# Layer 0's relation one-hot: from two copies on 128 partitions to one on 64

## The chip, the cores and the metric

The kernel runs on one core of one Trainium2 chip. The metric is the device time of the whole program in microseconds (us), the median of several runs. Engines are called PE (TensorE), PEld (its weight loads), DVE (VectorE), ACT (ScalarE), POOL (GpSimd) and SP (SyncE, which here only issues DMAs).

## The reference

Two graph attention layers run over 3125 nodes of 256 features and 50,000 edges sorted by destination. Only layer 0 looks up a relation. What matters of it:

```python
rel = rel_w[edge_relations]            # edge_relations: 50000 numbers of 0 to 63; rel_w 64 x 64
mod_k = K[src] + 0.2 * rel[:, None, :]
scores = jnp.einsum('ehd,ehd->eh', Q[dst], mod_k) / D ** 0.5
seg_max = jax.ops.segment_max(scores, dst, num_segments=N)
ex = jnp.exp(scores - seg_max[dst])
denom = jax.ops.segment_sum(ex, dst, num_segments=N)
w = ex / denom[dst]
agg = jax.ops.segment_sum(w[:, :, None] * V[src], dst, num_segments=N)
```

Layer 1 does the same kind of attention with 6 edge types whose keys and values are projected ahead, so its edges add no relation.

## The kernel before

The program is a row of phases with a barrier between them: `order_phase`, `setup_phase`, `rank_phase`, `project_phase`, `edge_phase` of layer 0, a merge, outputs and projections, then `edge_phase` of layer 1, a merge and the output.

`setup_phase` cuts the edges into `STEPS` = 220 steps of `EW` = 256 edges. It writes step data to `g.meta` in HBM: for each step a row of 256 local destinations (0 to 124) and a row of 256 relations, in bf16. There are two copies of it, `g.meta[0]` with the relation as it is and `g.meta[1]` with `NREL` = 64 added to it. Four DVE operations (L558 to L561) fill the tile `metab`, and two DMAs (L480) store it.

`edge_phase` takes one step after another as a software pipeline that is written out by hand, with no loop on the chip. In slot k each engine does its part of the steps k, k-1, k-2 and so on. The parts that matter:

- POOL gathers the keys and values of step j (two indirect DMAs of 256 KB, L1174) into a ring `kv` of 22 steps. It waits for the ring's place by `sum_ready`.
- SP loads step data for a pair of steps (L1192) into the ring `meta` of three pairs, broadcast over partitions. In layer 0 the lower 64 partitions get copy 0 and the upper 64 copy 1, 1024 values each. Layer 1 needs the destinations alone, and one DMA brings 512 values to all 128 partitions. SP also loads flags (L1200) and stores `sums` (L1225) and `stat` (L1215, L1220), all in one queue.
- DVE compares `meta` with the partition's number (L1365), which makes the one-hot `hot` of a pair. In layer 0, `hot` of the upper 256 columns is the relation one-hot: on partitions 0 to 63 for r, and once more on 64 to 127, since copy 1 holds r + 64.
- PE, `relation(j)`: the one-hot, as stationary operand, picks rows of the relation table into `psR`. The table in f32 is held as a sum of three bf16 parts, `relp[:, 0..2]`. `rel` stacks part 0 over part 1 on 128 partitions, so for each half f one matmul of 128 rows adds parts 0 and 1 (L1276) and one of 64 rows adds part 2 (L1277). It waits for `hot_ready` and for `key_ready` of step j-2.
- PE, `look_up(j)`: six matmuls with the destination one-hot (125 rows) pick the queries into `psQ` (L1287). It waits for `prod_ready` of step j-2. Later in the same slot come four matmuls that sum step k-17 into `psA` (L1328).
- DVE adds `psR` to the keys (`add_relation`, L1373), builds the one-hot of the sum (L1400), multiplies by `psQ` (`multiply`, L1383), adds `psA` to the accumulator (L1409) and reduces (L1388). Every 11 steps form a batch with a softmax chain over DVE, PE and ACT.
- ACT scales the values (L1236) and copies the ends of `psA` (L1255).

Ahead of the slots, DVE clears the accumulator (L1335), sets a column of `kv` (L1337), scales and splits the relation table (L1340 to L1346) and raises `start_ready`, for which PE waits. SP and POOL start without waiting for it.

Of the kernel before, what the change touches and what calls it, by code (L numbers as in the profile page):

```python
# [4 lines left out]
FP = mybir.dt.float32  # L5
BF = mybir.dt.bfloat16
I32 = mybir.dt.int32
ALU = mybir.AluOpType
# [8 lines left out]
DK = D // H  # L17
NR = 6
NREL = 64
# [4 lines left out]
EW = 256  # L24
NROW = -(-E // EW)
STEPS = NROW + NT - 1
Q = STEPS // 2
# [71 lines left out]
class Persistent:  # L99


    def __init__(self, ctx, nc):
# [20 lines left out]
        self.meta = dram("meta", [2, STEPS, 2 * EW], BF)  # L123
# [265 lines left out]
def setup_phase(nc, g, x):  # L389

    with ExitStack() as ctx:
# [7 lines left out]
        start = sb("start", [NT, 1], FP)  # L399
# [12 lines left out]
        metab = sb("metab", [Q, 2, 4, EW], BF)  # L412
# [61 lines left out]
        def _(sp):  # L474
# [4 lines left out]
            for a in range(2):  # L479
                sp.dma_start(g.meta[a].rearrange("(q b) w -> q b w", b=2),  # L480
                             metab[:, :, 2 * a:2 * a + 2, :].rearrange("q b a e -> q b (a e)")).then_inc(meta_stored, 16)
# [7 lines left out]
            sp.wait_ge(meta_stored, 16 * 6)  # L489
# [28 lines left out]
        def _(dve):  # L518
# [40 lines left out]
            t.done(nc.vector.tensor_copy(metab[:, :, 2, :], dloc[:, :, :]))  # L559
            t.done(nc.vector.tensor_scalar(metab[:, :, 3, :], EF[:, 2, :, :], float(NREL), None, ALU.add))  # L560
# [515 lines left out]
HOTP = 2  # L1076
DRAIN = STEPS + SCORE - WEIGH
HOTA = 3
METAR = 3
# [15 lines left out]
def edge_phase(nc, g, layer, table, rel_w):  # L1095

    L = f"g{layer}_"
    with ExitStack() as ctx:
# [20 lines left out]
        relf = sb("relf", [2 * NREL, DK], FP) if layer == 0 else None  # L1119
        relp = sb("relp", [2 * NREL, 3, DK], BF) if layer == 0 else None  # L1120
        rel = sb("rel", [2 * NREL, DK], BF) if layer == 0 else None
# [60 lines left out]
        def _(sp):  # L1182
            if layer == 0:
                for n in range(2):
                    sp.dma_start(relf[n * NREL:(n + 1) * NREL, :], rel_w).then_inc(rel_loaded, 16)

            def load_meta(p):
                if p >= METAR:
                    sp.wait_ge(hot_ready, p - METAR + 1)
                for a in range(2 if layer == 0 else 1):  # L1190
                    rows = slice(a * 64, a * 64 + 64) if layer == 0 else slice(0, 128)
                    sp.dma_start(meta[rows, p % METAR, :, :],  # L1192
                                 g.meta[a, 2 * p:2 * p + 2, 0:MW].partition_broadcast(rows.stop - rows.start)) \
                        .then_inc(meta_loaded[p % METAR], 16)
# [7 lines left out]

            for p in range(METAR):
                load_meta(p)
# [53 lines left out]
        def _(pe):  # L1258
# [10 lines left out]
            def relation(j):  # L1269
                pe.wait_ge(hot_ready, j // 2 + 1)  # L1270
                if j >= 2:
                    pe.wait_ge(key_ready, j - 1)
                for f in range(2):
                    cols = slice(EW + f * 128, EW + f * 128 + 128)
                    out = psR[j % 2][:, f * DK:(f + 1) * DK]
                    nc.tensor.matmul(out, hot[:, (j // 2) % HOTP, j % 2, cols], rel[:, :], start=True, stop=False)  # L1276
                    ins = nc.tensor.matmul(out, hot[0:NREL, (j // 2) % HOTP, j % 2, cols], relp[0:NREL, 2, :],  # L1277
                                           start=False, stop=True)
                ins.then_inc(relation_ready, 1)
# [53 lines left out]
        def _(dve):  # L1333
            t = Tally(dve, dve_own)
            t.done(nc.vector.memset(flat(g.acc_ends[:, :, :]), 0.0))  # L1335
            if layer == 0:
                t.done(nc.vector.memset(kv[:, :, :, 2 * D:2 * D + 1], 1.0))  # L1337
            if layer == 0:
                dve.wait_ge(rel_loaded, 32)
# [5 lines left out]
                t.done(nc.vector.tensor_copy(rel[0:NREL, :], relp[0:NREL, 0, :]))  # L1345
                t.done(nc.vector.tensor_copy(rel[NREL:2 * NREL, :], relp[NREL:2 * NREL, 1, :]))  # L1346
# [11 lines left out]
            def one_hot(j):  # L1358
# [3 lines left out]
                dve.wait_ge(meta_loaded[p % METAR], (32 if layer == 0 else 16) * (p // METAR + 1))  # L1362
# [1186 lines left out]
```

## Time and profile before

| | us |
|---|---|
| median of 3 runs (2950.2 to 2954.39) | 2950.74 |
| the profiled execution | 2947.49 |
| its span, first to last instruction | 2945.6 |
| edge phase of layer 0 in it | about 225 to 1000 |
| edge phase of layer 1 in it | about 1986 to 2700 |

The profile shows one execution. The stages differ in what limits them: over the whole span PE is busy 56%, DVE 58%, ACT 42% and POOL 48%, while in the edge phases some engines are busy over 90%. So each part of the change has to be read in its own stage.

### The profile page before, as it was taken

To read this page: it belongs to the slowest core of one execution; us is meant where nothing else is said; L and a number is where in the kernel's file an instruction comes from. 1 tells how busy PE (TensorE), PEld (TensorE's weight loads), DVE (VectorE), ACT (ScalarE), POOL (GpSimd) and SP (SyncE) were. 2 spreads that over 40 slices of the span, in tenths; PEclk is the share of its full clock that TensorE was granted. 3 is DMA by queue.
4 is the path that set the end of the run, shared out by engine and by line. 5 is a ranking of instruction groups with operands and counts; after the bars stand their busy time and mean duration, and the time that the engine had idled before them with its cause. 6 is when DMAs were issued, how large, how long until landed. Compare 5 with 4: busy or idle time off the path is not lost. (4 is left out here: it accounts for less than half of the span.)

```text
span 2945.6 us, 34462 instructions
## 1 busy us (share of the span) xinstructions
PE 1656.4 (56%) x7665; PEld 1060.0 (36%) x7665; DVE 1697.2 (58%) x3752; ACT 1231.0 (42%) x4349; POOL 1399.8 (48%) x1506
## 2 busy tenths in 40 slices
PE   0281877777777523131120699912776777675285
PEld 0140555555555312010010355501544445443253
DVE  4652999999999815410000233333877788787165
ACT  0130577777777601100000122200787778886021
POOL 0036366666666236477777000005566666661134
PEclk9995689889999856565555799965789888887587
DMA  3136599898999322310000122235788788883311
GB/s 96 48 107 184 116 211 212 198 205 202 206 204 206 60 71 80 117 32 0 21 1 21 63 122 121 121 112 175 168 198 207 199 190 197 201 205 60 97 61 35
DMA packets 207968, 377.74 MB, mean 128 GB/s; under 512 B 52845, under 2 KB 129596, under 8 KB 204527
## 3 DMA queue, kind: packets, MB, share of 16 engines
q0 software_dynamic: 83936, 233.00, 34.9%
q1 hardware_dynamic: 117564, 136.19, 15.3%
q10 hardware_dynamic: 6280, 6.41, 0.7%
q8 instruction: 72, 1.18, 0.2%
q14 instruction: 116, 0.95, 0.2%
HBM read 310.87 MB, written 65.41 MB: 128 GB/s over the span
## 5 line engine op out<-in xcount | busy, mean ns | idle before, releaser
L1174 POOL DMA_INDIRECT g_kv<-kv,idx x880 | 862.3, 980 | 569.5 <-PE g_psA L1328 230.5
L1236 ACT ACTIVATE g_kv<-g_kv,g_W 128x64 f32<-128x64 f32 x3408 | 864.5, 334 | 139.5 <-DVE g_W L1461 84.4
L1287 PE MATMUL g_psQ<-Qs,g_hot 125*128 x2640 | 443.2, 311 | 286.0 <-issue 207.6
L1328 PE MATMUL g_psA<-g_kv,g_hota 128*127 128x257 f32 x1760 | 535.5, 433 | 38.9 <-issue 21.8
L144 POOL DMA_INDIRECT moved<-word_cols,to_cols x392 | 388.1, 990 | 151.0 <-issue 121.2
L1287 PEld LDWEIGHTS g_psQ<-Qs,g_hot 125*128 125x128 bf16 x2640 | 258.8, 107 | 428.6 <-issue 363.5
L1383 DVE TENSOR_TENSOR g_kv<-g_kv,g_psQ 128x512 f32<-128x512 f32 x440 | 299.0, 680 | 174.9 <-remote 146.5
L1328 PEld LDWEIGHTS g_psA<-g_kv,g_hota 128*127 128x127 f32 x1760 | 342.0, 216 | 110.2 <-issue 51.2
L1388 DVE TENSOR_REDUCE g_S<-g_kv 128x8 f32<-128x512 f32 x440 | 298.3, 678 | 1.1
L2040 PE MATMUL t_psR<-t_R,t_kvT 64*125 64x384 f32 x400 | 100.2, 549 | 283.7 <-issue 203.1
L2095 DVE SCALAR_TENSOR_TENSOR t_hm<-type_row,t_psH 128x250 f32<-128x250 bf16 x75 | 26.6, 411 | 396.7 <-DMA g_kv<-kv,idx 239.2
L2054 PE MATMUL t_psM<-t_W,t_hm 128*125 128x384 f32 x600 | 218.5, 515 | 7.7 <-issue 7.7
L2144 ACT COPY t_qkv<-t_psM 125x384 f32<-125x384 f32 x50 | 21.5, 482 | 464.0 <-DMA g_kv<-kv,idx 293.8
L1255 ACT COPY g_ends<-g_psA 31x257 f32<-31x257 f32 x440 | 160.9, 366 | 114.8 <-PE g_psA L1328 53.4
L1409 DVE TENSOR_TENSOR acc<-acc,g_psA 127x257 f32 x440 | 181.8, 413 | 24.7 <-ACT g_ends L1255 11.9
L1400 DVE TENSOR_TENSOR g_hota<-iota,ecol 128x254 f32<-128x254 f32 x440 | 182.5, 415 | 5.2 <-PE g_psA L1328 3.6
L1373 DVE TENSOR_TENSOR g_kv<-g_kv,g_psR 128x512 f32<-128x512 f32 x220 | 148.7, 676 | 24.2 <-remote 17.9
L2040 PEld LDWEIGHTS t_psR<-t_R,t_kvT 64*125 64x125 f32 x400 | 39.9, 195 | 334.3 <-issue 222.9
L786 POOL DMA_INDIRECT y_word<-moved,rowi x2 | 2.1, 1033 | 326.2 <-ACTq L736 325.9
L2054 PEld LDWEIGHTS t_psM<-t_W,t_hm 128*125 128x125 f32 x600 | 113.7, 196 | 89.4 <-issue 27.0
L1276 PE MATMUL g_psR<-g_rel,g_hot 128*128 128x64 bf16 x440 | 91.0, 207 | 56.4 <-issue 36.9
L2105 DVE COPY acc<-t_psR 125x384 f32<-125x384 f32 x100 | 54.5, 556 | 103.5 <-DMA g_kv<-kv,idx 69.8
(336 smaller groups left out, 1817.7 us busy)
## 6 DMA issues: line engine op xcount, KB each, us to landing
g_meta<-meta SPq DMA_DIRECT2D x330, 128.0 KB
kv<-acc SPq DMA_DIRECT2D x25, 1500.0 KB
g_kv<-kv,idx POOLq DMA_INDIRECT x880
sums<-g_ends SPq DMA_DIRECT2D x440, 2.0 KB
moved<-word_cols,to_cols POOLq DMA_INDIRECT x392
kv<-p_qkv SPq DMA_DIRECT2D x25, 250.0 KB
joint<-y_zero SPq DMA_DIRECT2D x1, 3137.2 KB
f_joint<-joint ACTq DMA_DIRECT2D x5, 627.4 KB
```

The costliest lines, as they stand in the source:

```text
L144: nc.gpsimd.indirect_dma_start(out=self.words.rearrange("r (e o) -> (r e) o", o=1), out_offset=bass.IndirectOffsetOnAxis(ap=self.to_cols[: ...
L1174: nc.gpsimd.indirect_dma_start(out=kv[:, j % KVRING, f, 0:2 * D], out_offset=None, in_=table[0:rows_in, :], in_offset=bass.IndirectOffsetO ...
L1236: ins = nc.scalar.activation(rows, rows, ACT.Copy, scale=W[:, (j // G) % 2, f, h, j % G:j % G + 1])
L1255: nc.scalar.copy(ends[96:PE_ROWS, j % ENDR, :], psA[j % SUMS][96:PE_ROWS, 0:SUMW]).then_inc(ends_ready, 1)
L1287: ins = nc.tensor.matmul(psQ[j % 2][:, f * D:(f + 1) * D], hot[0:P, (j // 2) % HOTP, j % 2, f * 128:f * 128 + 128], Q2[:, bass.ds(t * (3 * ...
L1328: ins = nc.tensor.matmul(psA[j % SUMS][0:PE_ROWS, 0:SUMW], hota[:, j % HOTA, f, :], kv[:, j % KVRING, f, D:D + SUMW], start=(f == 0), stop ...
L1373: nc.vector.tensor_tensor(keys, keys, r.unsqueeze(2).to_broadcast([128, 2, H, DK]), ALU.add) \
L1383: nc.vector.tensor_tensor(keys, keys, psQ[j % 2][:, :].rearrange("p (f d) -> p f d", f=2), ALU.mult) \
L1388: nc.vector.reduce_sum(S[:, (j // G) % 2, :, :, j % G], by_head(key_part(j)), axis=AX.X) \
L1400: nc.vector.tensor_tensor(hota[:, j % HOTA, :, :], g.iota[:, :].unsqueeze(1).to_broadcast([128, 2, PE_ROWS]), g.ecol[:, j, :].unsqueeze(2) ...
L1409: nc.vector.tensor_tensor(acc2[:, bass.ds(base, SUMW)], acc2[:, bass.ds(base, SUMW)], psA[j % SUMS][0:PE_ROWS, 0:SUMW], ALU.add).then_inc( ...
L2054: ins = nc.tensor.matmul(psM[b][0:P, 0:HALF], hm[:, k % 2, n, c * P:(c + 1) * P], Wt[:, c, n, cols], start=False, stop=(n == NTY - 1 and c ...
```

## The change

The second copy of the step data goes. `setup_phase` drops two DVE operations and one DMA. In `edge_phase` the relation one-hot stays on partitions 0 to 63 alone, and `relation(j)` becomes three matmuls of 64 rows for each half, one for each bf16 part; `rel` and the DVE copies into it go, and the table is loaded once. The upper 64 partitions get only the 256 destinations of each step in layer 0. Their relation columns are set to -1 once, by a new memset, so that `hot` is 0 there. For this the loads of step data wait on SP for `start_ready`, in both layers. In layer 1 the one load for a pair over 128 partitions becomes two of 64.

```diff
-        self.meta = dram("meta", [2, STEPS, 2 * EW], BF)
+        self.meta = dram("meta", [STEPS, 2 * EW], BF)
...
-            t.done(nc.vector.tensor_copy(metab[:, :, 2, :], dloc[:, :, :]))
-            t.done(nc.vector.tensor_scalar(metab[:, :, 3, :], EF[:, 2, :, :], float(NREL), None, ALU.add))
...
-                for n in range(2):
-                    sp.dma_start(relf[n * NREL:(n + 1) * NREL, :], rel_w).then_inc(rel_loaded, 16)
+                sp.dma_start(relf[:, :], rel_w).then_inc(rel_loaded, 16)
...
-                for a in range(2 if layer == 0 else 1):
-                    rows = slice(a * 64, a * 64 + 64) if layer == 0 else slice(0, 128)
-                    sp.dma_start(meta[rows, p % METAR, :, :],
-                                 g.meta[a, 2 * p:2 * p + 2, 0:MW].partition_broadcast(rows.stop - rows.start)) \
+                for a, width in ((0, MW), (1, EW)):
+                    rows = slice(a * 64, a * 64 + 64)
+                    sp.dma_start(meta[rows, p % METAR, :, 0:width],
+                                 g.meta[2 * p:2 * p + 2, 0:width].partition_broadcast(64)) \
...
+            sp.wait_ge(start_ready, 1)
             for p in range(METAR):
                 load_meta(p)
...
-                    nc.tensor.matmul(out, hot[:, (j // 2) % HOTP, j % 2, cols], rel[:, :], start=True, stop=False)
-                    ins = nc.tensor.matmul(out, hot[0:NREL, (j // 2) % HOTP, j % 2, cols], relp[0:NREL, 2, :],
-                                           start=False, stop=True)
+                    for n in range(3):
+                        ins = nc.tensor.matmul(out, hot[0:NREL, (j // 2) % HOTP, j % 2, cols], relp[:, n, :],
+                                               start=(n == 0), stop=(n == 2))
...
+                t.done(nc.vector.memset(meta[64:128, :, :, EW:2 * EW], -1.0))
...
-                t.done(nc.vector.tensor_copy(rel[0:NREL, :], relp[0:NREL, 0, :]))
-                t.done(nc.vector.tensor_copy(rel[NREL:2 * NREL, :], relp[NREL:2 * NREL, 1, :]))
```

On SP's queue, at the head of the edge phase of layer 0, before (in brackets what a row waits for; some names of semaphores are those of an earlier phase that used the same one):

```order
L1185 DMA g_relf<-in_L_gnn_rel_w_dram 64x64 x2
L1192 DMA g_meta<-meta 64x1024 x6
L1200 DMA g_fl<-flags 11x516 x4
L1192 DMA g_meta<-meta 64x1024 [waits g0_hot_ready]
L1192 DMA g_meta<-meta 64x1024
```

And at the same place now:

```order
L1180 DMA g_relf<-in_L_gnn_rel_w_dram 64x64
L1187 DMA g_meta<-meta 64x1024 [waits g0_start_ready]
L1187 DMA g_meta<-meta 64x2x256
L1187 DMA g_meta<-meta 64x1024
L1187 DMA g_meta<-meta 64x2x256
L1187 DMA g_meta<-meta 64x1024
L1187 DMA g_meta<-meta 64x2x256
L1195 DMA g_fl<-flags 11x516 x4
```

The first six loads and the flags behind them have moved behind DVE's `start_ready`, and every second load is of two pieces of 256 values.

On SP's queue at the head of the edge phase of layer 1, before:

```order
L1192 DMA g_meta<-meta 128x2x256 x3
L1200 DMA g_fl<-flags 11x516 x4
L1192 DMA g_meta<-meta 128x2x256 [waits g0_hot_ready] x7
L1215 DMA stat<-g_top 88x1x1 [waits g0_top_ready]
L1220 DMA stat<-g_total 88x1x1 [waits g0_total_ready]
```

And now:

```order
L1187 DMA g_meta<-meta 64x2x256 [waits g0_start_ready]
L1187 DMA g_meta<-meta 64x2x256 x5
L1195 DMA g_fl<-flags 11x516 x4
L1187 DMA g_meta<-meta 64x2x256 [waits g0_hot_ready]
L1187 DMA g_meta<-meta 64x2x256
L1187 DMA g_meta<-meta 64x2x256 [waits g0_hot_ready]
```

Each pair of steps has two loads in place of one, and the first of them waits for DVE.

On PE, one step of layer 0 (`relation` and `look_up`), before:

```order
L1276 MATMUL g_psR<-g_rel,g_hot 128x64 [waits g0_key_ready,g0_hot_ready]
L1277 MATMUL g_psR<-g_relp,g_hot 128x64
L1276 MATMUL g_psR<-g_rel,g_hot 128x64
L1277 MATMUL g_psR<-g_relp,g_hot 128x64
L1287 REGISTER_ALU [waits g0_prod_ready,g0_hot_ready]
```

And now:

```order
L1273 MATMUL g_psR<-g_relp,g_hot 128x64 [waits g0_key_ready,g0_hot_ready]
L1273 MATMUL g_psR<-g_relp,g_hot 128x64 x5
L1283 REGISTER_ALU [waits g0_prod_ready,g0_hot_ready]
L1283 REGISTER_ALU
L1283 ISA
```

Six matmuls stand where four stood, ahead of the same look-up and with the same waits.

## Rows read from the trace of the kernel before

**Rows 1.** Busy time by stretch: length, PE, PEld, DVE, ACT, POOL, PE clock, DMA, GB/s.

```profile
236.00:245.00 9.00, 5.73 (x30) 3.40 (x29) 2.75 (x4) 0.00 (x0) 6.63 (x8) 0.50 1.03 298
...
290.00:1000.00 710.00, 542.67 (x3113) 372.75 (x3114) 662.46 (x1345) 506.29 (x1899) 415.86 (x421) 0.89 0.85 188
...
2048.00:2700.00 652.00, 470.20 (x2266) 316.31 (x2266) 527.52 (x1160) 514.61 (x1930) 389.42 (x396) 0.85 0.80 183
```

**Rows 2.** Who waited for whom, DVE alone, 290 to 990: total us, times, longest.

```profile
DVE g_kv L1383 <- remote: 13.9, 12, 2.5
DVE g_kv L1383 <- PE g_psQ L1287: 9.5, 17, 1.0
```

**Rows 3.** First of the setup's two DVE operations that go (timeline: start, duration).

```profile
39.76 0.43 DVE L559 CAST metab<-dloc 110x512 bf16<-110x512 f32 x1
```

**Rows 4.** Start of layer 0's edge phase in order of time (start, duration; DVE and SP).

```profile
226.62 3.78 SPq L1192 DMA_DIRECT2D g_meta<-meta  x6
...
234.00 0.17 DVE L1345 COPY g_rel<-g_relp 64x64 bf16<-64x64 bf16 x1
234.21 0.35 DVE L1346 COPY g_rel<-g_relp 64x64 bf16<-64x64 bf16 x1
234.71 0.88 DVE L1365 TENSOR_SCALAR g_hot<-g_meta,part 128x1024 bf16<-128x1024 bf16 x2
...
290.92 0.69 DVE L1373 TENSOR_TENSOR g_kv<-g_kv,g_psR 128x512 f32<-128x512 f32 x1 [5.60 <-remote]
...
293.36 0.68 DVE L1373 TENSOR_TENSOR g_kv<-g_kv,g_psR 128x512 f32<-128x512 f32 x1
...
297.83 0.68 DVE L1373 TENSOR_TENSOR g_kv<-g_kv,g_psR 128x512 f32<-128x512 f32 x1
```

**Rows 5.** A memset of 2-byte values on DVE (line L804): duration min/median/max in ns.

```profile
L804 DVE MEMSET y_flagb<- x1: 273/273/273, 1948.4 to 1948.4; 110x258 uint32 x1
```

**Rows 6.** Start of layer 1's edge phase in order of time.

```profile
1986.37 1.56 SPq L1192 DMA_DIRECT2D g_meta<-meta  x3
...
1993.48 0.62 DVE L1365 TENSOR_SCALAR g_hot<-g_meta,part 128x512 bf16<-128x512 bf16 x2
...
2047.23 0.69 DVE L1383 TENSOR_TENSOR g_kv<-g_kv,g_psQ 128x512 f32<-128x512 f32 x1 [11.19 <-remote]
...
2048.82 0.68 DVE L1383 TENSOR_TENSOR g_kv<-g_kv,g_psQ 128x512 f32<-128x512 f32 x1
...
2051.71 0.68 DVE L1383 TENSOR_TENSOR g_kv<-g_kv,g_psQ 128x512 f32<-128x512 f32 x1
```

**Rows 7.** PE in order of time: relation matmuls of a slow and a fast step.

```profile
607.98 0.23 PE L1277 MATMUL g_psR<-g_relp,g_hot 64*128 64x64 bf16 x1
608.14 0.24 PE L1276 MATMUL g_psR<-g_rel,g_hot 128*128 128x64 bf16 x1
...
612.99 0.19 PE L1276 MATMUL g_psR<-g_rel,g_hot 128*128 128x64 bf16 x1
613.12 0.20 PE L1277 MATMUL g_psR<-g_relp,g_hot 64*128 64x64 bf16 x1
613.25 0.20 PE L1276 MATMUL g_psR<-g_rel,g_hot 128*128 128x64 bf16 x1
```

**Rows 8.** Who waited, all engines, 400 to 900: total us, times, longest.

```profile
PE g_psQ L1287 <- issue: 56.4, 85, 2.8
```

**Rows 9.** Queue q1, SP's DMAs: packets, MB, share of 16 engines; 400:900, then 2200:2600.

```profile
q1 hardware_dynamic: 16801, 20.98, 16.5%
...
q1 hardware_dynamic: 22083, 9.56, 9.6%
```

**Rows 10.** One group by shape, 400 to 900: busy us, mean ns, idle before.

```profile
L1373 DVE TENSOR_TENSOR g_kv<-g_kv,g_psR 128x512 f32<-128x512 f32 x153 | 103.4, 676 | 1.8 <-remote 1.4 <-PE g_psR L1277 0.3 <-issue 0.2
```

**Rows 11.** Who waited for whom, DVE alone, 2048 to 2680.

```profile
DVE g_hot L1365 <- issue: 10.4, 8, 1.8
...
DVE g_hot L1365 <- DMA g_meta<-meta: 2.1, 2, 1.2
```

More of the change, by code:

```diff
@@ L411, in setup_phase @@
         valid = sb("valid", [Q, 2, EW], FP)
-        metab = sb("metab", [Q, 2, 4, EW], BF)
+        metab = sb("metab", [Q, 2, 2, EW], BF)
         step_key = sb("step_key", [Q, 2, EW], FP)
@@ L478, in _ @@
             sp.wait_ge(meta_ready, 1)
-            for a in range(2):
-                sp.dma_start(g.meta[a].rearrange("(q b) w -> q b w", b=2),
-                             metab[:, :, 2 * a:2 * a + 2, :].rearrange("q b a e -> q b (a e)")).then_inc(meta_stored, 16)
+            sp.dma_start(g.meta.rearrange("(q b) w -> q b w", b=2), metab[:, :, :, :].rearrange("q b a e -> q b (a e)")) \
+                .then_inc(meta_stored, 16)
             sp.wait_ge(flags_ready, 1)
@@ L488, in _ @@
                 sp.dma_start(g.step_keys[n], rows[:, :, :].rearrange("q b e -> q (b e)")).then_inc(kept_stored, 16)
-            sp.wait_ge(meta_stored, 16 * 6)
+            sp.wait_ge(meta_stored, 16 * 5)
             sp.wait_ge(kept_stored, 16 * 2)
@@ L1118, in edge_phase @@
         ends = sb("ends", [128, ENDR, SUMW], FP)
-        relf = sb("relf", [2 * NREL, DK], FP) if layer == 0 else None
-        relp = sb("relp", [2 * NREL, 3, DK], BF) if layer == 0 else None
-        rel = sb("rel", [2 * NREL, DK], BF) if layer == 0 else None
+        relf = sb("relf", [NREL, DK], FP) if layer == 0 else None
+        relp = sb("relp", [NREL, 3, DK], BF) if layer == 0 else None
         psQ = [ctx.enter_context(nc.psum_tensor(f"{L}psQ{s}", [128, 512], FP)) for s in range(2)]
@@ L1337, in _ @@
                 t.done(nc.vector.memset(kv[:, :, :, 2 * D:2 * D + 1], 1.0))
+                t.done(nc.vector.memset(meta[64:128, :, :, EW:2 * EW], -1.0))
             if layer == 0:
-                dve.wait_ge(rel_loaded, 32)
+                dve.wait_ge(rel_loaded, 16)
                 t.done(nc.vector.tensor_scalar(relf[:, :], relf[:, :], 0.2, None, ALU.mult))
@@ L1361, in one_hot @@
                     return
-                dve.wait_ge(meta_loaded[p % METAR], (32 if layer == 0 else 16) * (p // METAR + 1))
+                dve.wait_ge(meta_loaded[p % METAR], 32 * (p // METAR + 1))
                 if p >= HOTP:
```

## The prediction

> **What bounds the kernel now.** I read the busy times by stretch first, since the change touches only the setup and the two edge phases. In layer 0's edge phase DVE is busy for 662.46 of 710 us, PE for 543, ACT for 506, POOL for 416, and the DMA engines for 0.85 of the stretch [rows 1]. So DVE sets the pace, and all that can be won there is its idle time, 710 - 662.46 = 47.5 us. In layer 1 no engine is full: DVE 527.5 of 652 us, ACT 514.6, DMA 0.80; the loop of gather, sums and a freed ring place sets the pace with pauses on all of them. Then the waits: where DVE is idle in layer 0. The largest entries stand before `multiply` (L1383): 13.9 us released by "remote", which is an event the profile can't name, and 9.5 us by PE's look-up [rows 2]. Last come the two starts in order of time [rows 4, 6] and PE's own order [rows 7]. What a DVE step costs (L1373, L1383, L1388, L1400, L1409) the change doesn't touch: L1365 still compares 128x1024 values. So it can act only through waits.
>
> **The change part by part.**
>
> *Setup.* Two DVE operations of 0.43 us go; they stand in a row of DVE work, each start 0.46 us after the last [rows 3]. Nothing else is late there, so the phase ends 2 x 0.46 = 0.9 us sooner. The store that goes with them is hidden beside the DVE work behind it. Term: -0.9 us.
>
> *DVE ahead of layer 0's slots.* L1345 and L1346 go: from 234.00 to the next operation at 234.71 that is 0.7 us [rows 4]. The new memset writes 3 x 2 x 256 = 1536 values of 2 bytes on each partition. L804 wrote 516 such values in 0.273 us [rows 5], so 1536 take at most three times that, 0.81 us, and some 0.1 us less if a part of it is fixed cost. Term: +0.1 us. The other operations on the table halve their partitions, not their columns: 0.
>
> *The wait of SP, layer 0.* The six first loads were issued at 226.62, under DVE's long clearing, and the first one-hot ran at 234.71 without idle time [rows 4]. Now they start when DVE is done, at about 234.8, and the first one-hot waits for a landing. Behind SP's wait are queued the other loads and the flags; DVE waits for them, and PE for DVE. No row shows how long a load takes to land while POOL's gathers fill the queues. What hides it: before, DVE was starved anyway. The row at 290.92 is the fourth L1373 of the stage, so only three steps got through in 56 us; there it waited 5.60 us more, and from there it ran without a pause [rows 4]. So the late start costs the steps that no longer fit before 290.92, each at the pace after it: from 293.36 to 297.83 are two steps, 2.24 us each. From below 0 steps, from above all three, 6.7 us. I take one step, since three steps in 56 us mean long waits between them, and a landing of some us makes DVE miss one of them at most: +2.2 us. DVE being the bound, it is not given back.
>
> *The same in layer 1.* Loads at 1986.37, one-hots at 1993.48, and the row at 2047.23 is the sixth multiply, so five steps through before it; then two steps from 2048.82 to 2051.71, 1.45 us each [rows 6]. From 0 to 5 x 1.45 = 7.2 us; I take one step: +1.5 us.
>
> *PE, relation.* Six matmuls for four. In a slow step a relation matmul follows the last after 0.16 us (607.98 to 608.14). In a fast one it is 0.13 us, behind one of 128 rows (612.99 to 613.12) as behind one of 64 (613.12 to 613.25) [rows 7]; a matmul of half the rows is no cheaper. So each step has 2 x 0.13 to 2 x 0.16 = 0.26 to 0.33 us more, 220 steps 57 to 73 us of PE time. What hides it: the look-up behind it may not start before `multiply` of two steps back. In 85 of about 153 steps PE stood idle there, 56.4 us, 0.66 each [rows 8], and that takes up the 0.3. In the rest PE is catching up, but its look-up is made for a `multiply` two slots on. From below 0; from above, 0.3 us in each of the 29 idle times of DVE before L1383, 9 us [rows 2]. I take +1, near the lower end, since most steps have the idle time.
>
> *Less step data in layer 0.* The upper half's load shrinks from 64 pieces of 2 KB to 128 of 512 B. Layer 1's loads are all of 512-byte pieces: q1 took 9.6% of 16 engines for 400 us, 614 us for 22083 packets, 28 ns each. In layer 0 it took 16.5% of 16 x 500 = 1320 us for 16801 packets [rows 9]. Of those, 152 loads of 64 pieces are 9728; the other 7073 at 28 ns are 197 us, so a 2 KB piece takes (1320 - 197) / 9728 = 115 ns. Then 76 loads change from 4864 x 115 = 559 us to 9728 x 28 = 272 us: 287 of 8000, 3.6 points of the DMA engines' 85 to 90. Nobody is seen waiting for a gather in layer 0: L1373, which needs it, sat idle for 1.8 us of 500 [rows 10]. So the gain is bounded by 0 and by the "remote" idle before L1383, 13.9 us, plus 3 before L1373. Should small pieces crowd the queue, it is a loss of some us. I take -2.
>
> The trace prices the 512-byte piece at a quarter of the 2 KB one, so the saving is by bytes. The Trainium skill's page "DMA: Bandwidth & Descriptors" (section "Measured (HBM→SBUF, 128 partitions, SWDGE, issued from GpSimd)") says otherwise: a DMA of 64 KB takes 0.95 us where one of 4 KB takes 0.68, and below 64 KB the descriptors rule. By its figures, halving a 128 KB load would save an estimated quarter of its time, not half, and cutting layer 1's load in two would cost some. The sum would be 1 to 3 us higher by it.
>
> *Layer 1's loads in two.* The same bytes and pieces, one more issue of 0.5 us on SP per pair (1.56 us for three, [rows 6]), whose queue isn't full. The second half starts 0.5 us later, which matters where DVE waits for step data: 10 times, 12.5 us [rows 11]. From above 10 x 0.5 = 5 us; from below -5, if two shorter loads side by side land sooner than one. I take +1.
>
> **Sum.** -0.9 + 0.1 + 2.2 + 1.5 + 1 - 2 + 1 = +2.9 us on the profiled execution's 2947.49. That one lies 3.2 us below the median, so I put the sum on the median: 2950.7 + 2.9 = 2953.6, say **2953.5 us**.
>
> **The rivals.**
>
> *B, lighter queues pay.* The "remote" idle times of DVE come from crowded DMA queues, and 3.6 points less clear them. For: such idle time also ends the starved stretch, 5.60 us at 290.92, and with the first gathers landed the next operations run without a pause [rows 4]. Against: layer 1 has less step data and a lower DMA share, and its DVE idles more. Price: 13.9 + 3 = 16.9 in place of 2: 2953.5 - 15 = 2938.5 us.
>
> *C, slower: the first step data lands behind the gathers.* Place: the head of both edge phases. POOL issues eight gathers in 9 us there, and the DMA engines are full (1.03) [rows 1], so some seven gathers of 256 KB are ahead when SP may start. If the loads land only when that backlog is gone, all three steps of layer 0 and all five of layer 1 are lost: 6.7 - 2.2 + 7.2 - 1.5 = 10 us more, 2963.5 us. It decides once the first load takes more than about 20 us to land; below that most of it is hidden by the starved stretch. For: how full they are. Against: they serve SP's queue beside POOL's. The Trainium skill, same page, section "Queues, rings and completion order", says that each engine goes round between the queues packet by packet, which would land them in a few us; no row here shows it.
>
> *D, PE turns late.* In the catching-up steps the 0.3 us lands in front of the look-up and the sum, and DVE idles longer each time: 29 x 0.3 = 9 in place of 1: 2961.5 us. It decides where PE has less than 0.26 us idle before its look-up. For: 9.5 us of waits carry PE's name. Against: the two-slot lead.
>
> **How the numbers follow.** Forecast 0.43, with a range of its own of 2946 to 2960; B 0.25, C 0.16, D 0.16. A measurement can tell about 0.2%, 5.9 us, from no change: faster is below 2944.8, slower above 2956.6. Faster: 0.21 of B and 0.03 of the forecast's low end, 0.24. Slower: 0.13 of C, 0.12 of D and 0.09 of the forecast's high end, 0.34. Same: the rest, 0.42. The range takes in B and its far side down to 2934, C and D, and a part of both together up to 2968.
>
> **What would show it.** PE's relation should show 1320 matmuls at the same spacing, and less idle time before L1287, with layer 0's stretch from the first free step to the end within 5 us of before. Count the `multiply` operations before DVE runs free in either layer: one fewer each for the forecast, three and five fewer for C. SP's q1 share in layer 0 should fall from 16.5% to about 13%. B shows as fewer "remote" us before L1383, D as more with PE's name. The forecast is wrong if layer 0's slots change their length by over 8 us, or if layer 1's do, which only the split load touches.

## The result, and the profile after

| | before | after |
|---|---|---|
| median, us (10 runs each) | 2950.47 (2945.72 to 2955.83) | 2968.20 (2961.38 to 2974.85) |
| profiled execution, us | 2947.49 | 2970.12 |
| its span, us | 2945.6 | 2968.0 |

The ratio is 1.0059 [1.0046, 1.0071]: 17.4 us slower by it, 17.7 by the two medians. The forecast was 2953.5.

In the profile after, lines have other numbers: hot L1360 (was L1365), `add_relation` L1368 (L1373), `multiply` L1378 (L1383), reduce L1383 (L1388), relation L1273 (L1276 and L1277), look-up L1283 (L1287), gathers L1170 (L1174), step data L1187 (L1192), and the new memset L1334.

Where the extra time stands is read from the starts of DVE's `multiply`, one in each of 220 steps. In order of time (start, duration), after: steps 20 and 219 of layer 0, then of layer 1.

```profile
339.27 0.69 DVE L1378 TENSOR_TENSOR g_kv<-g_kv,g_psQ 128x512 f32<-128x512 f32 x1 [1.43 <-issue]
...
998.32 0.68 DVE L1378 TENSOR_TENSOR g_kv<-g_kv,g_psQ 128x512 f32<-128x512 f32 x1
...
2090.45 0.68 DVE L1378 TENSOR_TENSOR g_kv<-g_kv,g_psQ 128x512 f32<-128x512 f32 x1
...
2701.51 0.68 DVE L1378 TENSOR_TENSOR g_kv<-g_kv,g_psQ 128x512 f32<-128x512 f32 x1
```

The same four of before:

```profile
337.11 0.69 DVE L1383 TENSOR_TENSOR g_kv<-g_kv,g_psQ 128x512 f32<-128x512 f32 x1 [0.72 <-remote]
...
987.81 0.68 DVE L1383 TENSOR_TENSOR g_kv<-g_kv,g_psQ 128x512 f32<-128x512 f32 x1
...
2078.26 0.69 DVE L1383 TENSOR_TENSOR g_kv<-g_kv,g_psQ 128x512 f32<-128x512 f32 x1 [0.63 <-PE g_psQ L1287]
...
2677.95 0.68 DVE L1383 TENSOR_TENSOR g_kv<-g_kv,g_psQ 128x512 f32<-128x512 f32 x1
```

Layer 0 takes 659.1 us for these 199 steps, before 650.7. Layer 1 takes 611.1, before 599.7. So 8.4 and 11.4 of the 22.4 us between the two spans lie in the steady slots, and layer 1 lost more than layer 0, though the only edit to its slots is the cut load. Two single executions are compared here, and such a stage length moves by some us from one to the next: layer 0's slots, left as before in both, took 655.7 us in l1_two_again and 661.9 in start_wait, on one chip. So the 8.4 us of layer 0 is hardly more than this scatter, and the experiments weigh the parts by medians.

**The stretches.** Busy time by stretch, after (length, PE, PEld, DVE, ACT, POOL, PE clock, DMA, GB/s), which answers to [rows 1]; the third is a part of the second, the last is layer 1, set 10 us later since the stage starts later.

```profile
236.00:245.00 9.00, 2.18 (x18) 1.42 (x18) 1.49 (x4) 0.00 (x0) 6.69 (x8) 0.50 0.89 249
290.00:1000.00 710.00, 506.40 (x3526) 340.58 (x3526) 653.92 (x1323) 500.74 (x1880) 414.64 (x421) 0.88 0.81 178
400.00:900.00 500.00, 352.34 (x2490) 238.58 (x2490) 459.48 (x938) 365.71 (x1373) 315.30 (x322) 0.91 0.87 193
2058.00:2722.00 664.00, 468.15 (x2268) 316.83 (x2268) 527.96 (x1159) 512.98 (x1925) 389.45 (x396) 0.85 0.80 180
```

PE did 413 more matmuls between 290 and 1000 than before and was busy 36 us less. DVE was busy 8.5 us less in the same 710 us: it did 1323 operations where it had done 1345.

**The starts.** Start of layer 0's edge phase in order of time, after; it answers to [rows 4].

```profile
233.14 1.34 DVE L1334 MEMSET g_meta<- 64x1536 bf16 x1 [0.38 <-DVE g_kv L1333]
...
242.28 0.49 DVE L1360 TENSOR_SCALAR g_hot<-g_meta,part 128x1024 bf16<-128x1024 bf16 x1 [6.23 <-issue]
...
290.26 0.69 DVE L1368 TENSOR_TENSOR g_kv<-g_kv,g_psR 128x512 f32<-128x512 f32 x1 [10.02 <-remote]
...
292.30 0.68 DVE L1368 TENSOR_TENSOR g_kv<-g_kv,g_psR 128x512 f32<-128x512 f32 x1
```

SP issued the first load at 236.13 and the one-hot of the first pair started at 242.28, so the pair's two loads had landed within 6.2 us. The row at 290.26 is the third L1368, where before the fourth stood at 290.92. The fourth came at 292.30: 1.4 us later than before.

In layer 1 the first one-hot waited as well. It answers to [rows 6]; the row at 2057.03 is the fifth multiply, the one at 2059.89 the sixth.

```profile
1999.28 5.52 DVE L1331 MEMSET acc<- 128x6550 f32 x1 [12.55 <-issue]
2009.82 0.35 DVE L1360 TENSOR_SCALAR g_hot<-g_meta,part 128x512 bf16<-128x512 bf16 x1 [5.02 <-DMA g_meta<-meta]
...
2057.03 0.69 DVE L1378 TENSOR_TENSOR g_kv<-g_kv,g_psQ 128x512 f32<-128x512 f32 x1 [13.69 <-remote]
...
2059.89 0.69 DVE L1378 TENSOR_TENSOR g_kv<-g_kv,g_psQ 128x512 f32<-128x512 f32 x1 [1.45 <-PE g_psQ L1283]
```

From the clearing of `acc` to the sixth multiply are 60.6 us; before it was 2047.23 - 1987.81 = 59.4. That is 1.2 us.

**Waits.** Who waited for whom on DVE, after (total us, times, longest): first 290 to 990, which answers to [rows 2], then 2060 to 2700, which answers to [rows 11].

```profile
DVE g_kv L1378 <- remote: 14.8, 14, 2.2
DVE g_kv L1378 <- PE g_psQ L1283: 14.7, 23, 1.9
...
DVE g_hot L1360 <- issue: 22.7, 16, 5.7
...
DVE g_hot L1360 <- DMA g_meta<-meta: 11.0, 9, 2.5
```

In layer 1 the idle time before the one-hot went from 12.5 us to 33.7, 25 times in place of 10. Where in a slot DVE's idle time stands turns out to be a poor guide (below), but it was the first hint at the cut load. In layer 0 the waits before `multiply` with PE's name went from 9.5 us to 14.7, which is the sign of rival D on a small scale.

**PE's relation.** In order of time, PE, after (one row merges six matmuls; its duration runs from the first start to the last end), answering to [rows 7]:

```profile
602.74 0.50 PE L1273 MATMUL g_psR<-g_relp,g_hot 64*128 64x64 bf16 x6
...
614.21 0.34 PE L1273 MATMUL g_psR<-g_relp,g_hot 64*128 64x64 bf16 x6
```

Six matmuls take 0.34 us in a fast step and 0.50 in a slow one. Before, four took 3 x 0.13 + 0.20 = 0.59 in a fast step. This was predicted with the wrong sign.

**SP's queue.** q1, packets, MB, share of 16 engines, 400 to 900 and 2212 to 2612, answering to [rows 9]:

```profile
q1 hardware_dynamic: 21513, 15.90, 13.7%
...
q1 hardware_dynamic: 22923, 9.48, 9.9%
```

### The profile page after: what moved, and what is told of

Its sections match the earlier page's. It is cut to its first block and busy times, and to the rows that moved or that the text cites. A ratio compares the mean times of both kernels' runs of the same rounds, so it can differ in the third digit from the quotient of the medians.

```text
span 2968.0 us, 35447 instructions
## 1 busy us (share of the span) xinstructions
PE 1624.3 (55%) x8105; PEld 1033.5 (35%) x8105; DVE 1697.5 (57%) x3749; ACT 1230.7 (41%) x4349; POOL 1398.0 (47%) x1506
## 3 DMA queue, kind: packets, MB, share of 16 engines
q8 instruction: 75, 1.23, 0.2%
## 5 line engine op out<-in xcount | busy, mean ns | idle before, releaser
L1170 POOL DMA_INDIRECT g_kv<-kv,idx x880 | 861.3, 979 | 590.3 <-PE g_psA L1324 239.5
L1283 PE MATMUL g_psQ<-Qs,g_hot 125*128 x2640 | 442.3, 311 | 327.9 <-issue 218.1
L1283 PEld LDWEIGHTS g_psQ<-Qs,g_hot 125*128 125x128 bf16 x2640 | 258.0, 107 | 475.2 <-issue 408.4
L1378 DVE TENSOR_TENSOR g_kv<-g_kv,g_psQ 128x512 f32<-128x512 f32 x440 | 299.1, 680 | 166.3 <-remote 95.2
L1383 DVE TENSOR_REDUCE g_S<-g_kv 128x8 f32<-128x512 f32 x440 | 298.4, 678 | 1.1
L1368 DVE TENSOR_TENSOR g_kv<-g_kv,g_psR 128x512 f32<-128x512 f32 x220 | 148.9, 677 | 33.1 <-remote 18.3
L1273 PE MATMUL g_psR<-g_relp,g_hot 64*128 64x64 bf16 x1320 | 83.3, 202 | 74.5 <-DVE g_hot L1360 28.6
L1360 DVE TENSOR_SCALAR g_hot<-g_meta,part 128x1024 bf16<-128x1024 bf16 (+1 forms) x220 | 92.5, 420 | 53.0 <-issue 34.6
```

The costliest lines, as they stand in the source:

```text
L1170: nc.gpsimd.indirect_dma_start(out=kv[:, j % KVRING, f, 0:2 * D], out_offset=None, in_=table[0:rows_in, :], in_offset=bass.IndirectOffsetO ...
L1283: ins = nc.tensor.matmul(psQ[j % 2][:, f * D:(f + 1) * D], hot[0:P, (j // 2) % HOTP, j % 2, f * 128:f * 128 + 128], Q2[:, bass.ds(t * (3 * ...
L1368: nc.vector.tensor_tensor(keys, keys, r.unsqueeze(2).to_broadcast([128, 2, H, DK]), ALU.add) \
L1378: nc.vector.tensor_tensor(keys, keys, psQ[j % 2][:, :].rearrange("p (f d) -> p f d", f=2), ALU.mult) \
L1383: nc.vector.reduce_sum(S[:, (j // G) % 2, :, :, j % G], by_head(key_part(j)), axis=AX.X) \
```

## The experiments

The theory after the first look: the cut of layer 1's load is the main cost (T1). The rivals: the late start of both layers (T2, with rival C as its large form), PE's six matmuls (T3, rival D), and the form of layer 0's step data (T4). Kernels of a group ran on one chip beside their own runs of before, and the chips differ (before took 2950.03, 2971.68 and 2957.5 us), so times are compared only within a group, and between groups only the ratios to before. A ratio is not the quotient of the two medians in its row; the two differ by up to 0.09% (l1_two_loads: 1.0039, by the medians 1.0030), so a difference of 0.1% between kernels is near the limit of what can be told.

| group | kernel | median us | ratio to before |
|---|---|---|---|
| 1 (2950.03) | l1_one_load | 2954.61 | 1.0010 [0.9998, 1.0022] |
| 1 | pe_three | 2954.81 | 1.0009 [0.9999, 1.0020] |
| 1 | l1_two_loads | 2959.01 | 1.0039 [1.0023, 1.0056] |
| 1 | early_clear | 2961.13 | 1.0039 [1.0024, 1.0055] |
| 2 (2971.68) | both_mended | 2975.21 | 1.0008 [0.9996, 1.0019] |
| 2 | one_wide_load | 2969.20 | 0.9985 [0.9976, 0.9993] |
| 2 | l1_by_step | 2971.07 | 0.9999 [0.9989, 1.0008] |
| 2 | l1_extra_small | 2975.99 | 1.0014 [1.0003, 1.0025] |
| 3 (2957.50) | l1_two_again | 2974.64 | 1.0056 [1.0039, 1.0074] |
| 3 | start_wait | 2959.47 | 1.0006 [0.9992, 1.0020] |
| 3 | by_columns | 2968.13 | 1.0041 [1.0024, 1.0057] |
| 3 | wide_two_parts | 2951.69 | 0.9980 [0.9968, 0.9993] |

### Layer 1's load: whole again, and cut alone

**l1_one_load** is the kernel after, with layer 1's load of a pair in one piece over 128 partitions as before.

```diff
-                for a, width in ((0, MW), (1, EW)):
-                    rows = slice(a * 64, a * 64 + 64)
+                for a, width in ((0, MW), (1, EW))[0:2 - layer]:
+                    rows = slice(a * 64, a * 64 + 64) if layer == 0 else slice(0, 128)
...
```

> The changed kernel, with layer 1's step data for a pair loaded in one DMA over 128 partitions again (SP still waits for start_ready). Theory S (the split load of layer 1 costs most of the loss): DVE's idle time before L1360 in layer 1 falls from 33.7 us back to about 12, and the time from 2968 to about 2958 us. Theory P (the loss is PE's six matmuls in layer 0 and the late starts, and the idle time before the one-hots of layer 1 only stands where another wait would stand): 2966 to 2968 us.

**l1_two_loads** is the kernel before, with nothing but that load cut in two by partition. **l1_two_again** is the same kernel in group 3.

```diff
-                for a in range(2 if layer == 0 else 1):
-                    rows = slice(a * 64, a * 64 + 64) if layer == 0 else slice(0, 128)
+                for a in range(2):
+                    rows = slice(a * 64, a * 64 + 64)
...
```

> The kernel before, with only layer 1's load of step data cut in two DMAs of 64 partitions. Theory S: about 10 us slower than before, 2960 us, and DVE's idle time before the one-hot in layer 1 rises from 12.4 to over 25 us. Theory P: within 3 us of before.

> The kernel before with layer 1's load cut by partition once more, on a possibly other chip, since the cut by step cost nothing where this one had cost 9 us. If it is the cut by partition that costs, the ratio to before is again 1.003 to 1.005. If the two results differ by the chip, it lies within 1.0015.

Measured: with the load whole, 1.0010 of before where the kernel after is at 1.0059. The cut alone gives 1.0039, 11.5 us by its ratio, and in group 3 1.0056, 16.6 us (9.0 and 17.1 by the medians); the second lies a little above the 1.003 to 1.005 that were expected. Both intervals lie clear of 1. So T1 holds: most of the loss comes from cutting this one load.

The finer expectation, that the idle time before the one-hot goes over 25 us with the cut, failed in the first run and held in the second, and with the load whole again it fell to 21.2 us in l1_one_load, not to 12. DVE's groups, 2065 to 2690 (busy us, mean ns, idle before), of the kernel before:

```profile
L1383 DVE TENSOR_TENSOR g_kv<-g_kv,g_psQ 128x512 f32<-128x512 f32 x206 | 140.0, 679 | 76.7 <-remote 61.4 <-PE g_psQ L1287 13.1 <-issue 2.1
...
L1365 DVE TENSOR_SCALAR g_hot<-g_meta,part 128x512 bf16<-128x512 bf16 x101 | 36.0, 357 | 12.4 <-issue 10.4 <-DMA g_meta<-meta 2.1
```

Of l1_two_loads:

```profile
L1383 DVE TENSOR_TENSOR g_kv<-g_kv,g_psQ 128x512 f32<-128x512 f32 x207 | 140.7, 680 | 91.2 <-remote 72.9 <-PE g_psQ L1287 12.1 <-issue 5.9
...
L1365 DVE TENSOR_SCALAR g_hot<-g_meta,part 128x512 bf16<-128x512 bf16 x103 | 36.9, 358 | 12.9 <-issue 9.0 <-DMA g_meta<-meta 3.8
```

And of l1_two_again:

```profile
L1383 DVE TENSOR_TENSOR g_kv<-g_kv,g_psQ 128x512 f32<-128x512 f32 x205 | 139.1, 678 | 53.2 <-remote 35.4 <-PE g_psQ L1287 17.2 <-issue 0.4
...
L1365 DVE TENSOR_SCALAR g_hot<-g_meta,part 128x512 bf16<-128x512 bf16 x103 | 37.4, 363 | 55.1 <-DMA g_meta<-meta 28.5 <-issue 26.4
```

One kernel, and the idle time stands once before `multiply` (91.2 against 12.9) and once before the one-hot (53.2 against 55.1). The sums, 104.1 and 108.3, are near each other, and above the 89.1 of before. The idle time before the one-hot is no sign of the cut by itself: start_wait, whose load is whole, has 34.7 us of it (and 68.7 before `multiply`). Here, where no engine is full, the same delay shows in one place or another; a single wait entry is no price for it.

How much got done tells more. Windows of 2065 to 2690, l1_one_load:

```profile
2065.00:2690.00 625.00, 436.23 (x2185) 294.39 (x2184) 501.79 (x1100) 491.70 (x1848) 391.50 (x396) 0.88 0.82 191
```

and l1_two_loads:

```profile
2065.00:2690.00 625.00, 439.00 (x2163) 294.93 (x2164) 497.21 (x1090) 493.11 (x1854) 388.77 (x396) 0.87 0.85 190
```

In the same 625 us DVE did 1090 operations in place of 1100, with nearly the same GB/s at a higher DMA share (0.85 against 0.82). The multiplies say the same: from step 20 to 219, l1_one_load takes 600.2 us, pe_three (whose layer 1 is that of before) 598.4, l1_two_loads 604.1 and early_clear 609.4. In group 3 it is 611.0 with the load cut (l1_two_again), and 602.3, 605.4 and 607.1 with it whole.

### Is it two DMAs, or their shape?

**l1_by_step** cuts the same load of before in two by step: each DMA brings 256 values to all 128 partitions. Bytes, pieces and number of DMAs are those of l1_two_loads.

```diff
...
+                        sp.dma_start(meta[:, p % METAR, a:a + 1, :],
+                                     g.meta[0, 2 * p + a:2 * p + a + 1, 0:MW].partition_broadcast(128)) \
+                            .then_inc(meta_loaded[p % METAR], 16)
```

> The kernel before, with layer 1's load cut in two by step (128 partitions x 256 values each) in place of by partition. If two DMAs for one pair are what costs (issue, or the later of two landings), it is as slow as the cut by partition, 2959 us. If the cut by partition costs by its shape (64 partitions), it stays within 3 us of before.

Measured 0.9999 [0.9989, 1.0008]. The intervals of the two cuts are apart, though no chip ran both. So two DMAs for a pair, and the wait for the later of two landings, cost nothing that can be told as such; what costs is tied to the form of the cut, each DMA over one half of the partitions.

That form also changes the issues on SP. The step data's issues in layer 1, 2200 to 2600 (ns min/median/max), of the kernel before, l1_by_step, l1_two_loads and l1_two_again:

```profile
L1192 SPq DMA_DIRECT2D g_meta<-meta x66: 381/382/713, 2201.1 to 2593.5; - x66
```

```profile
L1197 SPq DMA_DIRECT2D g_meta<-meta x130: 341/384/1752, 2202.6 to 2598.1; - x130
```

```profile
L1192 SPq DMA_DIRECT2D g_meta<-meta x132: 15/606/4471, 2201.8 to 2599.5; - x132
```

```profile
L1192 SPq DMA_DIRECT2D g_meta<-meta x130: 17/606/2291, 2201.2 to 2598.2; - x130
```

A DMA over 128 partitions holds SP for 0.38 us, whether it brings 128 KB or 64; one over 64 partitions holds it for 0.61. From the first issue of a pair to the end of its last, SP takes 0.38 us when the load is whole, 0.82 cut by step and 1.23 cut by partition (medians). So l1_by_step rules out a further 0.44 us of SP as a cost, not the further 0.85 us of the cut by partition.

**l1_extra_small** leaves the load whole and adds one DMA of 8 KB on 16 partitions behind it, for which DVE doesn't wait.

```diff
...
+                if layer == 1:
+                    sp.dma_start(spare[0:16, p % METAR, :], g.meta[0, 2 * p:2 * p + 1, 0:EW].partition_broadcast(16)) \
+                        .then_inc(spare_loaded[p % METAR], 16)
```

> The kernel before, with one more DMA of 8 KB (16 partitions x 256 values of step data, into a spare tile) behind each load of layer 1. DVE doesn't wait for it. If the issue on SP's queue is what costs, 5 to 9 us slower than before. If the cost is that DVE waits for the later of two landings, within 3 us of before.

Measured 1.0014 [1.0003, 1.0025]: some 4 us, between the two cases that were expected, and its interval decides for neither. An idle load of a sixteenth of the bytes costs more than a half of the real load in its own DMA over all partitions. Its issue takes SP 0.46 us (median, 2200 to 2600), more than a wide one. It points the same way, to narrow DMAs, but it also adds a wait on SP and bytes.

Whether the longer issues cost, or the transfers themselves, no run takes apart. Queue q1 took 9.4% of the 16 engines in l1_two_loads, 9.3% in l1_two_again and 9.6% in l1_by_step over the same 400 us. The Trainium skill has a rule for it: its page "SBUF — State Buffer" (section "Can I just issue two DMAs to hit both halves?") says that two DMAs at once, one at each half of the partitions, serialise, and that only one transfer over all 128 partitions reaches all of SBUF's ports. The runs agree in direction, +0.39% and +0.56% by partition against -0.01% by step. That ports are the cause here was not measured; beside SP's longer issues it stays one of two open candidates.

### The starts

**early_clear** is the kernel after, with the memset ahead of all other DVE work and a semaphore of its own; SP waits for that alone, in layer 0 only.

```diff
-            sp.wait_ge(start_ready, 1)
+            if layer == 0:
+                sp.wait_ge(meta_cleared, 1)
...
+            if layer == 0:
+                nc.vector.memset(meta[64:128, :, :, EW:2 * EW], -1.0).then_inc(meta_cleared, 1)
```

> The changed kernel, with the memset of the upper relation columns ahead of DVE's clearing of the accumulator and a semaphore of its own; SP waits for that in layer 0 and for nothing in layer 1. If the late starts cost what the trace shows (one step less before DVE runs free in layer 0, about 1.4 us, and 1.2 us in layer 1), the time falls by 2 to 3 us, to about 2965 us. If the late start does more, as by shifting the gathers against the steps for the whole phase, it falls by 6 us or more.

**start_wait** is the kernel before with only SP's wait for `start_ready`, in both layers.

```diff
+            sp.wait_ge(start_ready, 1)
             for p in range(METAR):
```

> The kernel before, with only SP's wait for start_ready ahead of the first loads of both layers. By the steps lost before DVE runs free (1.4 us in layer 0, 1.2 us in layer 1): 2 to 3 us slower. By the difference between the changed kernel and the one with the early memset: about 6 us slower. None: within 1 us.

**both_mended** is l1_one_load and early_clear together: what is left of the change are the three matmuls, layer 0's lighter loads and the shorter setup.

> The changed kernel with both costs outside layer 0's slots taken back: layer 1's load in one DMA, and the upper columns cleared first, so that SP waits for 1.3 us of DVE in layer 0 and for nothing in layer 1. What is left of the change is three matmuls, the smaller upper load of layer 0 and the shorter setup. If the costs add up (14 us for the split, 7 for the starts, off 2968): about 2948 us. If they overlap: 2952 to 2955 us, no better than the load in one alone (2954.6).

Measured: early_clear 1.0039, where after is 1.0059; the intervals overlap ([1.0024, 1.0055] and [1.0046, 1.0071]). By the number that is the 6 us of the second case, but the two were not measured beside each other. start_wait alone costs 1.0006 [0.9992, 1.0020], 1.8 us. And with the load whole, the early start earns nothing that can be told: 1.0008 for both_mended and 1.0010 for l1_one_load, so the costs don't add up to the 2948 us of the first case. So T2 is small: 1.8 us by the ratio, whose interval takes in nothing as well, and 1.4 + 1.2 = 2.6 us by the trace. Why early_clear seems to gain more than that over after isn't settled. No run shows the loads behind the whole backlog of gathers, as rival C had it: that would be 10 us or more.

### PE's three matmuls

**pe_three** is the kernel before with three matmuls of 64 rows in each half, data and loads untouched.

```diff
-                    nc.tensor.matmul(out, hot[:, (j // 2) % HOTP, j % 2, cols], rel[:, :], start=True, stop=False)
-                    ins = nc.tensor.matmul(out, hot[0:NREL, (j // 2) % HOTP, j % 2, cols], relp[0:NREL, 2, :],
-                                           start=False, stop=True)
+                    for n in range(3):
+                        ins = nc.tensor.matmul(out, hot[0:NREL, (j // 2) % HOTP, j % 2, cols], relp[0:NREL, n, :],
+                                               start=(n == 0), stop=(n == 2))
```

> The kernel before, with three relation matmuls of 64 rows in place of one of 128 and one of 64, and nothing else: both copies of the step data are still loaded. Theory P (PE turns late): slower than before by 6 to 9 us, 2957 to 2960 us, with more idle time of DVE before L1383 and L1373. Theory F (PE's idle time takes it up): within 3 us of before, 2948 to 2953 us.

Measured 1.0009 [0.9999, 1.0020], at most 6 us and perhaps nothing. PE's windows of 400 to 900 say what happened. First of the kernel before, all instructions, then its two relation lines alone (length, PE, PEld, clock, DMA, GB/s):

```profile
400.00:900.00 500.00, 379.61 (x2232) 263.32 (x2231) 466.84 (x954) 369.88 (x1389) 319.65 (x326) 0.92 0.91 204
...
400.00:900.00 500.00, 62.28 (x306) 30.67 (x306) 0.92 0.91 204
...
400.00:900.00 500.00, 62.22 (x306) 28.61 (x306) 0.92 0.91 204
```

Then pe_three, all, and its relation line:

```profile
400.00:900.00 500.00, 353.47 (x2487) 239.87 (x2485) 457.64 (x935) 364.28 (x1368) 314.22 (x320) 0.90 0.92 203
...
400.00:900.00 500.00, 54.86 (x903) 36.83 (x900) 0.90 0.92 203
```

The relation fell from 124.5 us to 54.9 with half as many matmuls again. DVE's waits for PE before `multiply` were 9.5 us in 700 [rows 2], so the gain is worth little; the idle time in front of the look-up only grew, from 56.4 us [rows 8] to this (after, 400 to 900):

```profile
PE g_psQ L1283 <- issue: 65.6, 76, 2.6
```

So rival D's cause, a PE that is busy longer, is gone. DVE did less in pe_three's window all the same (935 operations against 954). About half of that is the scatter of executions: l1_two_loads, whose layer 0 is that of before, did 945 on the same chip. Beside it pe_three's slots of layer 0 took 657.9 us against 654.9, and its waits before `multiply` with PE's name 13.0 us against 10.2. Both fit the 2.7 us of its ratio; what would cause them the runs don't show. The granted clock went from 0.92 to 0.90 as PE's busy time fell, and no run takes that apart.

**wide_two_parts** tests it from the other side: it is one_wide_load (below) without the third bf16 part of the relation table, two matmuls for three.

```diff
-                    for n in range(3):
+                    for n in range(2):
```

> As one_wide_load, with the third bf16 part of the relation table left out, so that relation(j) is two matmuls of 64 rows for each half, as many as in the kernel before. If the third matmul costs what the 64-row kernel lost against before (2.7 us): ratio about 0.9975 where one_wide_load had 0.9985. If PE's idle time takes it up: 0.9985.

Measured 0.9980 [0.9968, 0.9993] beside 0.9985 [0.9976, 0.9993] for one_wide_load: a third of the relation's matmuls gone brings nothing that can be told. The two ran on different chips, and the intervals take in both expected values.

### Layer 0's step data

**one_wide_load** is the kernel after with one DMA of a pair's full rows over all 128 partitions, and without the memset and SP's wait. The upper partitions hold relations too, which no matmul reads.

```diff
-                for a, width in ((0, MW), (1, EW)):
-                    rows = slice(a * 64, a * 64 + 64)
-                    sp.dma_start(meta[rows, p % METAR, :, 0:width],
-                                 g.meta[2 * p:2 * p + 2, 0:width].partition_broadcast(64)) \
-                        .then_inc(meta_loaded[p % METAR], 16)
+                sp.dma_start(meta[:, p % METAR, :, :], g.meta[2 * p:2 * p + 2, 0:MW].partition_broadcast(128)) \
+                    .then_inc(meta_loaded[p % METAR], 16)
```

> The changed kernel with one DMA of full rows over all 128 partitions for a pair in layer 0 (1024 values) and one of 512 values in layer 1, no memset and no wait for start_ready: 64 + 64 pieces of 2 KB by one issue. It has the bytes of the kernel before and the relation one-hot of 64 rows; the upper half of it is nought by itself, as r is under 64. Theory I (what costs is each further DMA on SP's queue, not its bytes): 2945 to 2949 us, below both_mended. Theory Y (bytes and pieces count): 2951 to 2955 us, above both_mended.

**by_columns** is both_mended with layer 0's load cut by column: destinations to 128 partitions, relations to the lower 64. The bytes are the same, in 384 pieces of 512 B a pair in place of 64 of 2 KB and 128 of 512 B.

```diff
+                for a in range(2 - layer):
+                    rows = slice(0, 64) if a else slice(0, 128)
+                    cols = slice(EW, 2 * EW) if a else slice(0, EW)
...
```

> As both_mended, but layer 0's step data come in one DMA of destinations over 128 partitions (512-byte pieces) and one of relations over the lower 64: the same 192 KB for a pair in two DMAs. If the two half-partition loads were what both_mended lost against one_wide_load: 1 to 4 us below the kernel before. If a second DMA in layer 0 or the 512-byte pieces cost: as both_mended, 2 to 4 us above before.

Queue q1 in 400 to 900 (packets, MB, share) for both_mended, one_wide_load and by_columns:

```profile
q1 hardware_dynamic: 21186, 15.70, 14.7%
```

```profile
q1 hardware_dynamic: 15395, 20.87, 17.2%
```

```profile
q1 hardware_dynamic: 35581, 15.70, 16.1%
```

In group 2, 256 KB a pair in one wide DMA (2969.20) beat 192 KB in two half-wide ones (2975.21) by 6 us, though it moves a third more bytes and takes more of the DMA engines, 17.2% against 14.7%. So neither bytes nor share set the time. The two kernels differ in the number of DMAs, their width, the size of the pieces and the memset with its wait, and no run takes these apart. SP takes 0.34 us a pair for the one wide DMA, and 1.10 for the two half-wide ones (medians, 400 to 900).

by_columns, with as many bytes as both_mended and twice the pieces, is at 1.0041 against 1.0008, about 12 us above before. Neither of its two cases held: it is neither below before nor 2 to 4 us above. One of its DMAs covers all partitions, and a pair takes 1.03 us of SP, less than in both_mended, so in layer 0 neither width nor SP's time orders the kernels by itself. It differs in shape as well as in the number of pieces, so how the two divide that loss is open.

one_wide_load is faster than both kernels: 0.9985 [0.9976, 0.9993], 4.5 us under before by its ratio and 2.5 by the medians. It keeps what the change meant to save in setup (one copy, two DVE operations) and pays none of its waits.

## Why the prediction was right or wrong

The kernel got slower, which the prediction gave 0.34 against 0.42 for no change that can be told, and 2968 us is 14.7 us above the forecast. It lies at the very end of the range, which went that far only for a part of C and D together. Neither of them is what happened, so that the range reached it is luck.

- **What bounds the kernel**: right for layer 0, where DVE was still busy 92% of the stretch. For layer 1 I wrote that a loop with pauses on all engines sets the pace, and then priced an edit to it by DVE's waits alone. That was the error that counts.
- **Layer 1's loads in two, +1 (bounds -5 and +5)**: the step that failed. It measured 11.5 and 16.6 us alone, and undoing it in the kernel after took away 0.0059 - 0.0010 = 0.49%, 14 us. I held that a second issue starts its half 0.5 us later and that this hurts only where DVE was seen waiting for step data, 10 times. l1_by_step has a second issue of 0.38 us and costs nothing, so the mechanism was wrong, not only its size: the shape of a DMA matters (its issue alone takes 0.61 us over 64 partitions), and its delay comes out before other operations too. A forecast with this term at 12 to 16 us would have said 2964 to 2969.
- **Setup, -0.9**: right by rows. After, L557 and L558 are followed by L561 with 1.03 us from the start of L557 to that of L561, where before it was 1.96 from the start of L558 to that of L564 (rows not shown). By the start of layer 0's edge phase it is lost in the scatter: DVE's clearing starts at 227.04, before at 226.81.
- **DVE ahead of the slots, +0.1**: wrong in one part. The memset took 1.338 us, over my upper end of 0.81. I had multiplied [rows 5] as 516 values of 2 bytes; the row reads 258 words of 4. The next line of the same trace, L805, wrote 516 bf16 values in 0.488 us, and three times that would have been 1.46. Elements count, not bytes. The Trainium skill's page "VectorE: DVE Perf Modes" (section "Zero memsets can be issued as uint32 (trn2)") says as much, and the trace agrees. It cost 0.5 us in the sum. A wait of 0.38 us ahead of the memset, and the table's operations, which took no less on 64 partitions, add the rest: from the end of the clearing to the end of the last operation ahead of the slots it is 3.5 us, before 2.2.
- **SP's waits, +2.2 and +1.5**: right in mechanism and near in size. One step fewer got through in each layer, as forecast; it cost 1.4 and 1.2 us, and start_wait measured 1.8 in all. The load landed within 6.2 us of its issue with the DMA engines at 0.89, so rival C falls. The rule of the Trainium skill's page "DMA: Bandwidth & Descriptors" (section "Queues, rings and completion order"), that an engine goes round between the queues, fits this.
- **PE's relation, +1 (rival D +9)**: wrong in sign on PE. I priced each matmul at the spacing of a 128-row and a 64-row one in turn, 0.13 us, and said that half the rows are no cheaper. Of one shape they follow each other after (0.34 - 0.19) / 5 = 0.03 us, since one of them lasts 0.19. That PE's time matters little was right: pe_three is at +0.09%, with an interval from -0.01% to +0.20%.
- **Less step data, -2 (rival B -15)**: the share of q1 fell to 13.7%, near the 13% forecast, and DMA's from 0.91 to 0.87, and no time came of it. both_mended holds this, the three matmuls and the shorter setup, and is at 1.0008 [0.9996, 1.0019]. Rival B is out: its 16.9 us would have put both_mended at about 0.994. The doubt that rested on the Trainium skill's page "DMA: Bandwidth & Descriptors", 1 to 3 us, had the right sign for both loads. For layer 1 that was luck: its reason, smaller DMAs, holds for l1_by_step too, which costs nothing.
- **Sum.** Setup -0.9, the starts with DVE's work ahead of them +1.8 to +2.6, PE 0 to +2.7, less data near 0, the cut 11.5 to 16.6: 12 to 21 us, around the 17.4 measured. The slots' length was to be the sign of error: over 8 us in either layer. They came out at 8.4 and 11.4, of which the first is within reach of the scatter between executions.

## What to carry to other kernels

Before a load is cut to save bytes, cut it alone in the kernel before and time it: a wide DMA with a third more bytes beat two narrow ones here. If it must be cut, try first a cut in which each DMA still covers all partitions and the pieces stay as large as they were, and look at how long each form holds the engine that issues it; by_columns shows that one wide DMA of the two is not enough. In a loop in which no engine is full, one wait entry is no price; compare how many operations got done in a stretch, and medians.

## What the runs showed that I had not expected

- A broadcast load of 128 KB cut by partition costs 0.39% and 0.56% of the kernel, about 0.10 to 0.15 us for each of 110 pairs; cut by step it costs -0.01%.
- Issuing a DMA over 64 partitions held SP for 0.61 us in layer 1, one over 128 partitions for 0.38, with the same 64 KB.
- Matmuls of 64 rows in a row start 0.03 us apart, and 0.13 us apart when they alternate with ones of 128 rows. The Trainium skill's page "TensorEngine Tiling (Array Packing)" (section "Key Properties") says that a change of tiling mode drains the engine. The rows fit that, in [rows 7] and in the window of pe_three, but no run shows the drain as the cause; I had not weighed it.
- The "remote" idle time in front of `multiply` and the idle time in front of the one-hot trade places between two executions of one kernel, on two chips (72.9 and 35.4 us "remote").
